# A recommendation tower (gather, dot interaction, MLP): one more gathered field in the first pair of tiles, tables loaded without pacing, and the last tile in buffers of its own

## The diff under test

- **One more gathered field in pair 0.** Field 20 is gathered in tiles 0 and 1 (28 rows each) and selected from pair 1 on. GpSimd has 434 gathers, TensorE 39 jobs. Pair 0 keeps four jobs, and table 20 is loaded and split last.
- **The start.** All four id rows of pair 0 are loaded first, into `dots_t` (free then), and the five tables follow at once, with no wait for landed quads. Table loads are written so that a partition takes 8 rows at a time (8 KB), as `ROWS_AT_ONCE` says, with the row numbers in the same order; with SELECT_CHUNKS = 8 the new arrangement has one such group a partition. TensorE starts with 7 quads in place of 11, and its jobs come after quads 1, 2, 4 and 5. ScalarE casts a table after its copy of such a quad, and VectorE splits it after its own.
- **Which quads a period turns.** `quad_turned` is new: period 1 has 7 quads (7 to 13), the others 6 and 8 as before, with numbers three lower: period 2 has quads 14 to 21 where it had 17 to 24, and period 15 now holds quads 106 to 111.
- **The last tile.** Tile 15's dots, turned dots and hidden layers lie in `rows`, and its four fills and its layers in PSUM banks that nothing else uses by then (`sel_ps`, `tr_ps`). Periods 15 and 16 become `last_periods`: tile 15's fills follow tile 14's layer 1 at once, none waits for a bank, and each fill is copied by both engines, two blocks each. Tile 14's layers 2 and 3 come between tile 15's fills and its `turn`.

```diff
-AHEAD = 4
+ROWS_AT_ONCE = 8
+GATHERED_FIRST = 1
+SELECT_AFTER = (1, 2, 4, 5)
...
+    def n_gathered(t):
+        return n_rows + (GATHERED_FIRST if t < PAIR else 0)
...
-    turns_at_start = quads + AHEAD
-    turns_odd, turns_even = 6, 8
     def quad_turned(t, at):
-        pairs_before, odd = divmod(t - 1, PAIR)
-        g = turns_at_start + pairs_before * (turns_odd + turns_even) + odd * turns_odd + at
+        g = t * quads + at + (t % PAIR if t > 1 else 0)
         return g if g < len(every_quad) else None
...
         def _(sp):
             def load_table(n):
-                table = tables[SELECTED[n]].rearrange("(p c) w -> p (c w)", c=SELECT_CHUNKS)
-                sp.dma_start(sel_raw[0:sprayed_rows, n, :], table[0:sprayed_rows, :]).then_inc(tables_loaded[n], DMA)
+                table = tables[SELECTED[n]].rearrange("(c p r) w -> p c (r w)", p=select_rows, r=ROWS_AT_ONCE)
+                raw = sel_raw[:, n, :].rearrange("p (c x) -> p c x", x=ROWS_AT_ONCE * width)
+                sp.dma_start(raw[0:sprayed_rows], table[0:sprayed_rows]).then_inc(tables_loaded[n], DMA)
...
-            for job in jobs(0)[:2]:
+            for job in jobs(0):
                 load_sel_ids(*job)
-            load_table(0)
-            for n in range(1, n_sel):
-                sp.wait_ge(rows_loaded[(n - 1) % quad_sems], rows_landed(n - 1) * DMA)
+            for n in range(GATHERED_FIRST, n_sel):
+                load_table(n)
+            for n in range(GATHERED_FIRST):
                 load_table(n)
...
         def _(pe):
             def gram(t, fill):
...
-                if turn_of_bank:
+                out = gram_out(t, fill)
+                if t == last_tile:
+                    pass
+                elif turn_of_bank:
                     pe.wait_ge(dots_copied[k], t * fills_each + turn_of_bank)
...
             def select(job, h):
-                    if p == 0:
-                        pe.wait_ge(tables_split, i + 1)
+                    if p < 2:
+                        pe.wait_ge(tables_split, (i - GATHERED_FIRST) % n_sel + 1)
...
             def odd_period(t):
...
+                if t == 1:
+                    turning(6)
...
+            def last_periods():
+                t = last_tile
...
+                gram(t - 1, 0)
+                turning(0)
+                gram(t - 1, 1)
+                turning(1)
+                gram(t - 1, 2)
+                gram(t - 1, 3)
+                turning(2)
+                turn(t - 1)
+                turning(3)
+                layer1(t - 1)
+                turning(4)
+                turning(5)
+                for fill in range(fills):
+                    gram(t, fill)
+                layer2(t - 1)
+                layer3(t - 1)
+                turn(t)
+                layer1(t)
+                layer2(t)
+                layer3(t)
...
-            for g in range(turns_at_start):
+            for g in range(quads):
                 for h in range(D_HALVES):
                     transpose(g, h)
-                for job in first_jobs[g - 2:g - 1] if g >= 2 else []:
+                if g in SELECT_AFTER:
+                    job = next(first_jobs)
                     for h in range(D_HALVES):
                         select(job, h)
...
+        def last_dots_copy(eng, who, copy, fill):
+            eng.wait_ge(gram_done[fill % 2], last_tile * fills_each + fill // 2 + 1)
+            for s in range(who * QUAD // 2, (who + 1) * QUAD // 2):
+                last = dots_block(copy, last_tile, fill, s)
+            last.then_inc(dots_copied[who], 1)
...
         def _(dve):
...
+            def last_periods():
...
+                layer1_copy(dve, 0, bias_relu, t - 1)
+                emb(4)
+                emb(5)
+                for fill in range(fills):
+                    last_dots_copy(dve, 0, copy, fill)
+                turn_dots(t)
+                layer2_copy(dve, 0, bias_relu, t - 1)
+                y_copy(t - 1)
+                turn_copy(dve, 0, copy, t)
...
-            next_jobs = first_jobs[1:] + jobs(1)[:1]
-            for g in range(turns_at_start):
+            next_jobs = iter(first_jobs[1:] + jobs(1)[:1])
+            for g in range(quads):
                 emb_copy(dve, 0, copy, g)
-                if 1 <= g <= n_sel:
-                    split_table(g - 1)
-                for job in next_jobs[g - 2:g - 1] if g >= 2 else []:
+                if g in SELECT_AFTER:
+                    split_table(SELECT_AFTER.index(g))
+                    job = next(next_jobs)
                     for half in range(2):
                         build_onehot(job, half)
+            for n in range(n_sel - GATHERED_FIRST, n_sel):
+                split_table(n)
...
         def _(act):
...
-            for g in range(turns_at_start):
-                if g < n_sel:
-                    high_table(g)
+            for g in range(quads):
                 emb_copy(act, 1, copy, g)
-                if 2 <= g < 2 + n_sel:
-                    copy_selected(0, jobs(0)[g - 2])
+                if g in SELECT_AFTER:
+                    high_table(SELECT_AFTER.index(g))
+                    copy_selected(0, next(first_jobs))
+            for n in range(n_sel - GATHERED_FIRST, n_sel):
+                high_table(n)
```

More of the change, by code:

```diff
@@ L74, in build, with places @@
     quads = -(-n_rows // QUAD)
-    def places(k):
-        return range(k * QUAD, min((k + 1) * QUAD, n_rows))
+    def n_gathered(t):
+        return n_rows + (GATHERED_FIRST if t < PAIR else 0)
+    rows_before = [sum(n_gathered(i) for i in range(t)) for t in range(tiles)]
+    assert n_gathered(0) <= quads * QUAD
+    def places(t, k):
+        return range(k * QUAD, min((k + 1) * QUAD, n_gathered(t)))
     quad_sems = RING // QUAD + 1
@@ L85, in slots @@
         t, k = every_quad[g]
-        return [(t * n_rows + place) % RING for place in places(k)]
-    def quad_of_row(j):
-        t, place = divmod(j, n_rows)
-        return t * quads + place // QUAD
+        return [(rows_before[t] + place) % RING for place in places(t, k)]
+    quad_of_row = [g for g, (t, k) in enumerate(every_quad) for _ in places(t, k)]
     def rows_landed(g):
-        return sum(len(places(every_quad[i][1])) for i in range(g % quad_sems, g + 1, quad_sems))
+        return sum(len(places(*every_quad[i])) for i in range(g % quad_sems, g + 1, quad_sems))
     def jobs(t):
@@ L227, in _ @@
             sp.dma_start(ctx_sb[:], dense_ctx.rearrange("(t p) n -> p t n", p=P)).then_inc(ctx_loaded, DMA)
-            for job in jobs(0)[2:4]:
-                load_sel_ids(*job)
             with nc.allow_non_contiguous_dma(reason="columns of a few hundred words, once"):
@@ L233, in _ @@
                 sp.dma_start(b2_sb[:], b2.rearrange("(k p) -> p k", p=P)).then_inc(weights_loaded, DMA)
-            for job in jobs(0)[4:]:
-                load_sel_ids(*job)
             for job in jobs(1):
@@ L257, in _ @@
                     pool.wait_ge(ids_loaded[t], DMA)
-                for slot, place in zip(slots(g), places(k)):
-                    j = t * n_rows + place - RING
-                    if j >= 0 and quad_of_row(j) >= freed:
-                        freed = quad_of_row(j) + 1
+                for slot, place in zip(slots(g), places(t, k)):
+                    j = rows_before[t] + place - RING
+                    if j >= 0 and quad_of_row[j] >= freed:
+                        freed = quad_of_row[j] + 1
                         pool.wait_ge(transposed[1], freed)
@@ L457, in sel_copy, with dots_block @@
                  ).then_inc(sel_copied[j % 2][u], 1)
+        def dots_block(copy, t, fill, s):
+            dots = dots_of(t).rearrange("p (f g) -> p f g", g=groups)
+            own, at = slice(s * fields, (s + 1) * fields), s % TILED * firsts
+            return copy(dots[own, :, fill * bank_groups:(fill + 1) * bank_groups].rearrange("p f g -> p g f"),
+                        gram_out(t, fill)[own, :, at:at + firsts])
         def dots_copy(eng, k, copy, t, turn_of_bank):
@@ L463, in dots_copy @@
             for s in range(QUAD):
-                own, at = slice(s * fields, (s + 1) * fields), s % TILED * firsts
-                last = copy(dots[own, :, fill * bank_groups:(fill + 1) * bank_groups].rearrange("p f g -> p g f"),
-                            gram_out[k][own, :, at:at + firsts])
+                last = dots_block(copy, t, fill, s)
             last.then_inc(dots_copied[k], 1)
+        def last_dots_copy(eng, who, copy, fill):
[3 more added lines that the diff above has]
+            last.then_inc(dots_copied[who], 1)
         def pack_copy(who, copy, t):
+            packed = packed_of(t)
             if who == 0:
@@ L518, in build_onehot @@
                 if half == 0:
-                    if j == 0:
+                    if job[0] == 0:
                         dve.wait_ge(numbers_loaded, DMA)
-                    dve.wait_ge(sel_ids_loaded[j % 2], (j // 2 + 1) * DMA)
```

(5 more changed lines are left out.)

169 lines of the change are left out of this document (124 added, 45 removed).

## The program it belongs to

```python
e = jnp.stack([tbl_0[ids[:, 0]], tbl_1[ids[:, 1]], ..., tbl_31[ids[:, 31]]], axis=1)   # [2048, 32, 256]
dots = jnp.einsum('bnd,bmd->bnm', e, e)
z = dots[:, iu, ju]                                   # the 496 pairs i < j
h = jnp.concatenate([z, dense_ctx], axis=1)           # [2048, 512]
h = jnp.maximum(h @ W_top1 + b_top1, 0.0)             # 512 -> 512
h = jnp.maximum(h @ W_top2 + b_top2, 0.0)             # 512 -> 256
y = h @ W_top3                                        # 256 -> 1
```

## Baseline

| what | value |
|---|---|
| median of 3 runs | 598.65 us (598.0 to 602.31) |
| the profiled execution's own time | 599.15 us |
| span of its profile | 597.6 us |
| granted TensorE clock, mean | 0.957 of full speed |
| GpSimd | 438 instructions, busy 417.9 us (70%) |
| TensorE | busy 514.4 us (86%) |
| VectorE, ScalarE | busy 362.2 us (61%), 266.9 us (45%) |
| moved by DMA | 70.03 MB, mean 117 GB/s |

### Its profile

How to read it: one execution, slowest core, us unless ns; L and a number is a source line. 1 busy time by engine, 2 the same in 40 slices (tenths; PEclk the granted TensorE clock), 3 DMA queues, 4 the chain that set the end, 5 groups by cost and what they waited for, 6 DMA issues and landing times.

```text
span 597.6 us, 16305 instructions
## 1 busy us (share of the span) xinstructions
PE 514.4 (86%) x7136; PEld 485.9 (81%) x7136; DVE 362.2 (61%) x755; ACT 266.9 (45%) x392; POOL 417.9 (70%) x438
## 2 busy tenths in 40 slices
PE   0453899999999899989999899989999799997676
PEld 0453899998989798978989798978989699986665
DVE  1444876757775766754775766754775576743332
ACT  0460545625553364533553464633553354634331
POOL 6777777777777777777777777777777777776000
PEclk9795999999999999997999999998999899998797
DMA  6997443444443443343444433343344444333000
GB/s 168 251 275 178 110 122 106 117 122 116 115 116 113 126 115 116 111 128 108 116 116 117 124 117 116 104 126 115 112 117 114 124 117 116 107 106 108 1 2 1
DMA packets 33769, 70.03 MB, mean 117 GB/s; under 512 B 13091, under 2 KB 18739, under 8 KB 33075
## 3 DMA queue, kind: packets, MB, share of 16 engines
q0 software_dynamic: 20736, 56.65, 33.4%
q1 hardware_dynamic: 12964, 12.35, 8.1%
HBM read 68.96 MB, written 0.01 MB: 115 GB/s over the span
## 4 chain that ended last, share of the span: by engine, by line
POOL 45%; PE 27%; issue 15%; DMA 7%; DVE 3%; ACT 1%; SPq 1%; POOLq 0%; DVEq 0%
POOL rows L264 45%; PE gram_ps L299 8%; PE sel_ps L359 8%; PE tr_ps L278 5%; PE gram_ps L321 4%; DMA rows<-in_tbl,ids_sb 3%; DMA sel_ids<-in_ids_by_field 3%; DVE onehot L525 2%; PE gram_ps L331 1%; ACT dots L465 1%; SPq L227 1%; PE gram_ps L310 1%; DVE emb_t L447 1%; DVE dots_t L532 0%; DVE dots L465 0%
## 5 line engine op out<-in xcount | busy, mean ns | idle before, releaser
L264 POOL DMA_INDIRECT rows<-in_tbl,ids_sb x432 | 417.2, 966 | 132.8 <-issue 128.0
L359 PE MATMUL sel_ps<-onehot,sel_high 125*128 125x256 f32 x640 | 164.0, 295 | 18.3 <-DVE onehot L525 16.1
L447 ACT COPY emb_t<-tr_ps 128x512 f32<-128x512 f32 (+1 forms) x112 | 123.7, 1108 | 93.5 <-PE tr_ps L278 92.7
L278 PE MATMUL tr_ps<-ident,rows 128*128 128x128 f32 x864 | 118.3, 281 | 46.8 <-DMA rows<-in_tbl,ids_sb 44.5
L359 PE MATMUL sel_ps<-onehot,sel_low 125*128 125x256 f32 x640 | 157.9, 285 | 0.0
L447 DVE COPY emb_t<-tr_ps 128x512 f32<-128x512 f32 (+1 forms) x112 | 119.7, 1084 | 45.5 <-PE tr_ps L278 44.7
L359 PEld LDWEIGHTS sel_ps<-onehot,sel_high 125*128 125x128 f32 x640 | 124.0, 194 | 24.0 <-issue 21.7
L278 PEld LDWEIGHTS tr_ps<-ident,rows 128*128 128x128 f32 x864 | 98.4, 144 | 53.4 <-DMA rows<-in_tbl,ids_sb 32.1
L299 PEld LDWEIGHTS gram_ps<-emb_t 128*64 128x64 f32 x4096 | 128.9, 143 | 9.9 <-issue 5.9
L299 PE MATMUL gram_ps<-emb_t 128*64 128x62 f32 x4096 | 134.3, 228 | 2.4 <-DVE hid_t L536 1.7
L525 DVE TENSOR_SCALAR onehot<-sel_ids,row_numbers 125x256 fp32r<-125x256 int32 x320 | 100.3, 381 | 57.5 <-PE sel_ps L359 35.5
(11 more groups left out here) (22 smaller groups left out, 109.3 us busy)
## 6 DMA issues: line engine op xcount, KB each, us to landing
rows<-in_tbl,ids_sb POOLq DMA_INDIRECT x432
sel_ids<-in_ids_by_field SPq DMA_DIRECT2D x40, 128.0 KB
sel_raw<-in_tbl SPq DMA_DIRECT2D x5, 896.0 KB
w_sb<-in_W_top SPq DMA_DIRECT2D x1, 1024.0 KB, 16.4
sel_raw<-in_tbl SPq DMA_DIRECT2D x5, 104.0 KB
w_sb<-in_W_top SPq DMA_DIRECT2D x1, 512.0 KB, 19.4
out_y<-hid_t SPq DMA_DIRECT2D x16, 0.5 KB
ids_sb<-in_ids SPq DMA_DIRECT2D x1, 240.0 KB, 3.0
```

The source lines that it names most:

```text
L264: pool.indirect_dma_start(out=rows[:, slot, :], out_offset=None, in_=tables[f], in_offset=bass.IndirectOffsetOnAxis(ap=ids_sb[:, t, f:f + ...
L278: last = nc.tensor.transpose(tr_ps[h][g % 2][:, j, :], rows[:, slot, h * P:(h + 1) * P], ident[:])
L359: last = nc.tensor.matmul(sel_ps[j % 2][:, h, :], table[:, i, c, h * P:(h + 1) * P], onehot[:, c, :], start=(c == 0 and table is sel_high) ...
L447: copy(emb_t[t % PAIR][:, h, :, at[0]:at[-1] + 1].rearrange("p (g s) f -> p f s g", s=QUAD), tr_ps[h][g % 2][:, 0:len(at), :].rearrange("p ...
```

## Forecast, written ahead of the run

GpSimd's gather stream, the last row's landing and the tail were taken as the bound. Span 597.6 - 15.3 (tail) + 2.5 (gathers) + 4 (start) = 588.8, plus 1.05 gives 589.9, say 590 us; range 582 to 602.

## On the chip

The kernel now needs 1.2% less time.

The changed kernel takes 592.35 us (median of 4 runs, 591.24 to 594.48), the one before 599.58 us (598.0 to 602.31) beside it: ratio 0.9879, 95% interval 0.9831 to 0.9927. The forecast was 590, and 582 to 602 for the range. The profiled execution took 592.67 us with a span of 590.6 us.

The account below looks back on a forecast made before the run.

Parts of the forecast that it names:

- What bounds: Whole kernel: time is GpSimd's gather stream, the last row's landing (1.8 us) and the tail after it (44.4 us before).
- Two gathers, +2.5 us: GpSimd's stream: two more gathers at 1.25 us each lengthen it by 2.5 us.
- The tail, L + 29.1: After the last row lands (at L): the span ends 29.1 us later in place of 44.4, saving 15.3 us.
- TensorE reaches the last row in time: Up to period 15: TensorE regains its lag, about 39 us against at most 35; fits narrowly, price 0.
- D: Rival at the end: TensorE has not caught up by period 15, the tail does not overlap; around 594 us, chance 0.08.
- The start, 4 us: Pair 0: each job waits for quad copy, cast and split, so GpSimd stalls on row slots, costing 4 us.
- The share of the gathers: DMA engines at the start: gathers get a fifth of the bytes beside table loads; a third would mean no stall.
- The id rows: Start: loading them ahead of the tables, 0.25 MB, is hidden by the wait for quad 1 and costs nothing.
- Costs nothing: Parts said to be free: 8 KB descriptors, id rows first, SyncE's waits left out, weights and context after the tables.
- Rival A: Start: no stall, as gathers get more DMA or copies overlap better; 585.9 us, 584 with full clock; chance 0.25.
- Rival B: Start: longer job chains or half-clock transposes add 4 to 8 us of stall; 594 to 598 us, chance 0.18.
- C: Rival at the start: table loads starve the rows, quad 1 comes at 36 us; 601 or 603 us, chance 0.09.

Follow-up runs that it names:

- e6: Changed kernel without the gathered field (five jobs in pair 0, 432 gathers), casts and splits ahead of the jobs, tables unpaced: 581.43 us, ratio 0.9675 to the kernel before.
- e1: Changed kernel with casts and splits of the tables taken out of the chain of jobs, ahead of them: 583.41 us, ratio 0.9692 to the kernel before.
- e8: Changed kernel with tile 14's layers 2 and 3 moved ahead of tile 15's fills: 593.49 us, ratio 0.9872 to the kernel before.
- e5: Changed kernel with tables loaded in 4 KB pieces in place of 8 KB: 588.22 us, one execution.
- e10: The changed kernel unaltered, measured once more: 591.39 us, ratio 0.9839 to the kernel before.
- e2: Kernel before with only the new last periods (15 and 16), old start and old quad numbering: 590.1 us, ratio 0.982 to the kernel before.
- e3: Changed kernel with the table loads paced again, each waiting for a landed quad: 584.96 us, ratio 0.9738 to the kernel before.
- e7: Changed kernel without the gathered field, casts and splits ahead of the jobs, tables paced: 582.48 us, ratio 0.9694 to the kernel before.

## Review

### Why the prediction was right, point by point

- **What bounds.** Right. Stream, landing and tail add up: 562.08 + 1.85 for the landing (1.8 forecast) + 26.7.
- **Two gathers, +2.5 us.** Right by the pitch, which stayed 1.25 us. e6 against e1, which also differ in a job that is hidden, is -2.0 us, but their intervals overlap.
- **The tail, L + 29.1.** The steps came as listed: `emb_t` ready at L + 2.5 (1.9), fills to L + 11.8 (11.4), turning of the dots at L + 13.1 (12.9), layer 1 at L + 17.1 (17.3). The term that was mis-sized is "layer 1 to the end", 11.8 us, which measured 9.6. I took layer 1 at the 5.81 us of the earlier trace rows, which had a granted clock of 0.64, after 4.36 us of idle time before `turn` and 0.55 behind it; now layers 2 and 3 of tile 14 stand in that gap, and it is 3.81. e8 takes them out, and it is 5.44 again (e5 shows that they are no guarantee). My bounds of 27.5 to 31 kept the 11.8 us in both, so the measured 26.7, and 24.5 in e10, lie below the lower one.
- **TensorE reaches the last row in time.** Right, with more room than forecast. After the start TensorE never waits for rows until 535.25 us, at quad 105, the last of period 14, so it was behind them all the way:

```profile
535.25 1.39 PE L332 MATMUL tr_ps<-ident,rows 128*128 128x128 f32 x8 [2.78 <-DMA rows<-in_tbl,ids_sb]
```

  From there to the last row it waits six times, 8.4 us in all, in the first profile, the last time for 2.69 us; in e10 three times, 5.2 us in all, the last time for 0.29. I had 4 us of room. Part of the difference is the largest lag, for which I took 35 us: GpSimd wants the slots of a quad of four rows some 24 gathers after its last row, which makes about 30 us (an estimate from the pitch). D (the tail does not overlap) fell for the changed kernel; e2 shows a tail that does not overlap, where the numbering is the old one.
- **The start, 4 us.** The mechanism was right, the size was off by a factor of 2.5, and the measured 10.1 us lie outside the 2 to 8 us of the forecast's own case. The term that was mis-sized is the chain of the jobs and when it begins. Quad 1 came at 28.3 us (25 forecast), and the jobs took longer, most of them at a lower clock, than the 5.4 us of the earlier trace rows:

```profile
35.30:42.00 6.70, 6.63 (x35) 6.63 (x36) 1.02 (x5) 0.04 (x1) 5.18 (x6) 1.00 1.00 239
...
72.70:79.40 6.70, 6.66 (x34) 6.67 (x35) 1.06 (x4) 0.00 (x0) 0.80 (x1) 0.57 0.07 20
```

(length; PE, PEld, DVE, ACT and POOL busy; clock, DMA share, GB/s.) The four jobs were 6.54, 5.48, 5.97 and 6.62 us, 24.6 in all against 21.5. (My terms from one job to the next add up to 12.0 us, not 11.9, which changes nothing.) Rows late by 3.3 us and jobs by 3.1, less 1.6 where copies overlapped, put the end of job 3 at 79.4 us, 4.8 late. The ring wanted quad 6's slot at 73.8 us, 0.7 sooner than I had it, so that wait was 6.7 in place of 1.1 us; quad 5 cost 1.1 us that I had not foreseen, quad 7 2.3 (2.1 forecast), and the last 1 us of the forecast did not come. The chain itself is seen in these rows, ScalarE's and VectorE's, of the first job and the next split:

```profile
30.27 1.01 ACT L537 COPY emb_t<-tr_ps 128x512 f32<-128x512 f32 x1 [6.82 <-PE tr_ps L332]
31.09 1.90 ACT L769 CAST sel_high<-sel_raw 125x2048 fp32r<-125x2048 f32 x1
41.95 1.06 ACT L545 COPY emb_t<-sel_ps 128x256 f32<-128x256 f32 x2 [8.96 <-PE sel_ps L416]
```

```profile
33.02 2.29 DVE L614 TENSOR_TENSOR sel_low<-sel_raw,sel_high 125x2048 fp32r<-125x2048 f32 x1 [2.59 <-ACT sel_high L769]
...
45.67 2.29 DVE L614 TENSOR_TENSOR sel_low<-sel_raw,sel_high 125x2048 fp32r<-125x2048 f32 x1 [1.35 <-ACT sel_high L769]
```

- **The share of the gathers.** I read a fifth from rows 8 and gave the packet by packet rule a sentence. The measured share was 29%, 1.04 of 3.60 MB, near the third that I had set aside. The counts of packets are equal in the changed kernel and in e5 from 15 to 30 us, so there the Trainium skill (DMA: Bandwidth & Descriptors, Queues, rings and completion order) is borne out on the alternation. It is not a full third because the gathers' 382 packets are 2.7 KB on average and the tables' 385 are 6.6 KB: each queue has small packets beside its 4 KB or 8 KB pieces. In the earlier trace rows the counts are not equal, 96 to 154; why was not tried, and an empty gathers' queue at times would do it. From 8 to 12 us of the changed kernel they are not either, 8 to 277, and no run here says why.
- **The id rows, "hidden by the wait for quad 1".** Wrong. Quad 1 was late though the gathers had more than a fifth, since the start was late: quad 0 came at 20.46 us. e3 has the same id rows and paced tables, and its quads 0 and 1 are both there at 18.34 us, where the kernel before had them at 15.76: some 2.6 us go with the id rows, and the rest with the unpaced tables.
- **Costs nothing: "leaving out the waits of SyncE frees only SyncE".** Right for SyncE alone; the price of the unpaced tables is in the start's term, and e3 puts it at about 7 us.
- **Cancelling errors.** The tail was 2.4 us better than its sum, the start 6.1 worse, splits and the first gather 1.9 better. The span came out 1.8 us above the forecast, the time 2.35. That two errors of 2.4 and 1.9 us stood against one of 6.1 is luck: the parts were right in kind, and their sizes did not earn a total so near.

Rival A (no stall) fell with the 10.1 us of waits. Rival B (a longer stall) is nearest to what happened at the start, though the tail kept its time below 594. C fell: the gathers moved 29% of the bytes and GpSimd kept its pitch (see the last section).

### What to carry to other kernels

When one engine's stream bounds the kernel, an edit that takes work off the tail also has to be read at the start: here a shorter start let a chain of quad copy, cast, split and job meet the ring's limit, and 10 of the 18 us went back. Preparation that needs only its own data (a cast that waits for its table alone) belongs ahead of anything that waits for another engine. And a bulk load that shares the DMA engines with a latency-bound stream takes bytes by the size of its pieces, so smaller pieces (one execution here) or a wait between loads protect the stream where something waits for its first rows. Where nothing is held up by them, as in e6 against e7, pacing moved nothing that the times can tell.

### What the runs showed of the hardware that I had not expected

- A gather that starts while VectorE subtracts two arrays in SBUF ends 0.80 to 0.83 us after it, in 29 of the 30 splits in six profiles. The exception is the gather of 3.47 us in the earlier trace rows, which ended 2.22 us after its split. In the changed kernel the splits end at 35.31 and 47.96 us, and these gathers at 36.13 and 48.78:

```profile
34.18 1.95 POOL L318 DMA_INDIRECT rows<-in_tbl,ids_sb  x1 [0.30 <-issue]
...
46.49 2.29 POOL L318 DMA_INDIRECT rows<-in_tbl,ids_sb  x1 [0.30 <-issue]
```

  How much it costs depends on where in the split the gather falls: five cost 5.9 us here, 9.4 in e1 (durations of 2.66 to 3.06 us). Why e1's are all long was not tried. The Trainium skill (SBUF — State Buffer, Who interferes with whom) says that a VectorE instruction with two SBUF inputs contends with a GpSimd instruction that reads SBUF, which fits.
- TensorE's clock takes its toll in one place or the other: the first two fills 5.58 us and layer 1 3.81 in the changed kernel, 3.95 and 5.44 in e8, each after idle time (2.69 and 0.94 us around the last transposes, 3.21 us before `turn`). In e10 and e1, where TensorE waited for neither, both were fast. The profile's clock column is not to be trusted for the first job: it says 1.00 from 35.3 to 42.0 us, where a job took 6.54 us, and 0.57 for a job of 6.62 us from 72.7 us; e10 shows the same, 1.00 beside a first job of 6.46 us.
- GpSimd's pace did not suffer from gathers that had not landed. When quad 1 was transposed, at 28.27 us, the 21st gather was under way and, if rows land in order, 12 had not landed, and the pitch stayed 1.25 us.
